# Moving the state-space factors of a later layer from VectorE to GpSimd and to an earlier place

**Trace summary.** The page is one execution under the profiler, slowest core; times in us unless marked ns, Lnnn a source line. Parts: engine busy times, 40 slices in busy tenths (PEclk is TensorE's granted clock), DMA queues, the critical chain, the costliest instruction groups (busy, mean ns, idle before and its releaser), DMA issues.

```text
span 545.9 us, 6926 instructions; the slowest of 8 cores (539.2 to 545.9 us)
## 1 busy us (share of the span) xinstructions
PE 375.3 (69%) x2523; PEld 286.1 (52%) x2523; DVE 354.9 (65%) x848; ACT 192.2 (35%) x375; POOL 195.5 (36%) x160
## 2 busy tenths in 40 slices
PE   1867899997533237899967978899965340572367
PEld 0357899996412223568755745578854110471234
DVE  4774699867899866557993733536743489825444
ACT  1242355443107535145532144246632231002422
POOL 4413466777359300023331059734422005201000
PEclk9995999999856566559987599569995565555559
DMA  7991243000110000898000000000009300000000
GB/s 187 299 303 45 57 133 99 3 2 1 54 41 0 2 0 0 269 300 305 3 0 1 0 1 2 1 0 2 1 1 307 127 0 0 0 0 1 0 0 4
DMA packets 5908, 34.84 MB, mean 64 GB/s; under 512 B 1249, under 2 KB 2066, under 8 KB 5106
## 3 DMA queue, kind: packets, MB, share of 16 engines
q1 hardware_dynamic: 5104, 34.26, 20.4%
q10 hardware_dynamic: 770, 0.13, 0.1%
HBM read 34.25 MB, written 0.03 MB: 63 GB/s over the span
## 4 chain that ended last, share of the span: by engine, by line
PE 47%; DVE 33%; ACT 4%; issue 4%; POOL 2%; DVEq 0%; ACTq 0%; POOLq 0%
PE banks L1520 3%; DVE room L2385 3%; PE banks L776 3%; PE banks L802 3%; PE banks L736 2%; DVE room L2382 2%; PE banks L1541 2%; PE banks L1557 2%; PE banks L1542 2%; PE banks L1543 2%; PE banks L1558 2%; PE banks L1561 2%; PE banks L1775 1%; PE banks L1676 1%; POOL room L466 1%
## 5 line engine op out<-in xcount | busy, mean ns | idle before, releaser
L1354 POOL TENSOR_TENSOR room<-room 128x768 bf16<-128x768 f32 (+1 forms) x24 | 40.7, 1696 | 122.2 <-ACT room L1393 100.3
L1416 DVE TENSOR_REDUCE room<-banks 128x1 f32<-128x512 f32 x64 | 35.2, 586 | 30.0 <-PE banks L1520 29.3
L1392 ACT ACTIVATE room<-banks 128x768 bf16<-128x768 f32 (+1 forms) x32 | 27.7, 864 | 45.7 <-PE banks L1543 44.2
L1541 PE MATMUL banks<-room,ctxT_hi 97*128 97x256 bf16 x104 | 31.8, 305 | 1.0 <-issue 1.0
L466 POOL TENSOR_TENSOR room<-room 128x1792 f32<-128x1792 f32 x7 | 23.5, 3359 | 23.8 <-ACT room L639 23.8
L736 PE MATMUL banks<-room 97*128 97x128 f32 x208 | 27.9, 296 | 5.8 <-issue 4.8
L1542 PE MATMUL banks<-room,ctxT_hi 96*128 96x256 bf16 x104 | 31.8, 306 | 0.0
L1543 PE MATMUL banks<-room,ctxT_lo 96*128 96x256 bf16 x104 | 31.6, 303 | 0.0
L1557 PE MATMUL banks<-room,ctx_hi 128*97 128x256 bf16 x104 | 27.5, 295 | 5.8 <-DVE room L1427 5.8
L736 PEld LDWEIGHTS banks<-room 97*128 97x128 f32 x208 | 27.1, 210 | 6.7 <-issue 6.7
L282 ACT ACTIVATE sd<-mv,eps 64x1 f32<-64x1 f32 (+1 forms) x17 | 5.0, 295 | 71.5 <-DVE mv L258 71.5
(11 more groups left out here) (552 smaller groups left out, 1010.7 us busy)
## 6 DMA issues: line engine op xcount, KB each, us to landing
room<-in_ctx_rows SPq DMA_DIRECT2D x10, 637.0 KB, 11.5
room<-in_moe SPq DMA_DIRECT2D x1, 6144.0 KB, 29.1
room<-in_ctx_T SPq DMA_DIRECT2D x9, 624.0 KB, 6.7
room<-in_moe SPq DMA_DIRECT2D x1, 4100.0 KB, 17.9
room<-in_l1s SPq DMA_DIRECT2D x1, 2048.0 KB, 10.3
room<-in_l1x SPq DMA_DIRECT2D x1, 1920.0 KB, 33.5
room<-in_l2x SPq DMA_DIRECT2D x1, 1920.0 KB, 35.2
room<-in_moe_b SPq DMA_DIRECT2D x1, 1024.0 KB, 19.9
```

Of the source, the lines that this page charges most:

```text
L1354: eng.tensor_tensor(pl[k % 3][:, 0:n, :], pf[k % 2][:, 0:n, :], ph[k % 3][:, 0:n, :], ALU.subtract).then_inc(sem, 1)
L1392: s.activation(ph[k % 3][:, 0:n, :], S_[k % 2][0:KP, 0:n, :], ACT.Exp).then_inc(f["x_ph"].sem, 1)
L1416: v.tensor_reduce(pm[:, u // 4, u % 4:u % 4 + 1], unit_bank(b, u)[:, 0:n], AX.X, ALU.max).then_inc(f["x_red"].sem, 1)
L1541: t.matmul(o, g.cT_hi[0:DC + 1, kk], qh[0:DC + 1, q], start=True, stop=False)
```

**Timings so far.**

| what | before |
|---|---|
| time, median of 3 runs | 546.9 us (545.49 to 565.39) |
| the profiled execution's time | 547.62 us |
| its span on the slowest core | 545.9 us |
| spans of the 8 cores | 539.2 to 545.9 us |
| busy: TensorE / VectorE / ScalarE / GpSimd | 375.3 / 354.9 / 192.2 / 195.5 us |
| chain of waits, by engine | TensorE 47%, VectorE 33%, ScalarE 4%, issue 4%, GpSimd 2% |

**Task.**

```
# fourth layer (the seventh is the same with other weights)
q = (x @ w_q).reshape(B, SQ, N_HEADS, D_HEAD)
k = (cond @ w_k).reshape(B, SKV, N_HEADS, D_HEAD)
v = (cond @ w_v).reshape(B, SKV, N_HEADS, D_HEAD)
attn = jnp.einsum('bqhd,bkhd->bhqk', q, k) * scale
attn = jax.nn.softmax(attn, axis=-1)
out = jnp.einsum('bhqk,bkhd->bqhd', attn, v).reshape(B, SQ, N_HEADS * D_HEAD)
return out @ w_out + b_out
...
# tenth layer, the filter: 128 channels, 64 states, L = 64 positions
dt = jnp.exp(log_dt)
A = A_re + 1j * A_im
C = C_re + 1j * C_im
dtA = dt[:, None] * A
dC = C * (jnp.exp(dtA) - 1.0) / A
powers = jnp.exp(dtA[:, :, None] * jnp.arange(L))
K = 2.0 * jnp.einsum('dn,dnl->dl', dC, powers).real
```

**Modification.** The first five steps (the factor w, and the first column of U) stay on VectorE: step 0 comes right behind the bias of the fourth layer, steps 1 to 4 at its steps k = 0, 1, 2 and 2. The squarings and doublings go to GpSimd: those of V ahead of GpSimd's first low half of that layer, those of U behind its last one, beside the self-attention. The square of a complex number now forms its imaginary part as a product and a sum. The flag that GpSimd's later products waited for is gone, since the factors are now made on the same engine.

```diff
-S4_SLOTS = [3, 6, 7, 10, 10, 11, 12, 14]
+S4_SLOTS = [0, 1, 2, 2]
...
     def pool(e):
+        if layer == 3:
+            g.s4["pool_v"](e)
         start_layer(g, e, layer)
...
         e.wait_ge(f["x_bias"].sem, f["x_bias"](1))
+        if layer == 3:
+            g.s4["dve_steps"](e, 0)
...
                     if slot == k:
-                        g.s4["dve_steps"](e, step)
+                        g.s4["dve_steps"](e, step + 1)
...
         ln1["dve"](e)
-
-        for step in range(len(S4_SLOTS), g.s4["n_steps"]):
-            g.s4["dve_steps"](e, step)
...
-    return dict(sp=nothing, dve=dve, act=act, pe=pe, pool=nothing)
+    def pool(e):
+
+        g.s4["pool_u"](e)
+
+    return dict(sp=nothing, dve=dve, act=act, pe=pe, pool=pool)
...
     def square(ln, v, dst, src):
-        a, b = t1[:, 0, :], t2[:, 0, :]
+        a, b, c = t1[:, 0, :], t2[:, 0, :], t1[:, 1, :]
         v.tensor_tensor(a, src[0], src[0], ALU.mult)
-        ln(v.tensor_tensor(b, src[1], src[1], ALU.mult))
+        v.tensor_tensor(b, src[1], src[1], ALU.mult)
+        ln(v.tensor_tensor(c, src[0], src[1], ALU.mult))
         v.tensor_tensor(dst[0], a, b, ALU.subtract)
-        ln(v.scalar_tensor_tensor(out=dst[1], in0=src[0], scalar=2.0, in1=src[1], op0=ALU.mult, op1=ALU.mult))
+        ln(v.tensor_tensor(dst[1], c, c, ALU.add))
...
             v.tensor_tensor(wr, q["er"], q["cs"], ALU.mult)
-            v.memset(Vr[:, LO - 1, :], 1.0)
-            v.memset(Vi[:, LO - 1, :], 0.0)
-            ln(v.tensor_tensor(wi, q["er"], q["sn"], ALU.mult))
-            v.tensor_copy(Vr[:, LO - 2, :], wr)
-            v.tensor_copy(Vi[:, LO - 2, :], wi)
+            v.tensor_tensor(wi, q["er"], q["sn"], ALU.mult).then_inc(f["s4_factor"].sem, 1)
+            e.wait_ge(f["s4_factor"].sem, f["s4_factor"](1))
...
-            ln(v.tensor_tensor(Ui[:, 0, :], q["er"], q["den"], ALU.mult))
-        elif step == 5:
-            square(ln, v, pw[0], w)
-            ln(extend(ln, v, Vr, Vi, slice(LO - 2, LO), slice(LO - 4, LO - 2), pw[0]))
...
+            v.tensor_tensor(Ui[:, 0, :], q["er"], q["den"], ALU.mult).then_inc(f["s4_first"].sem, 1)
+
+    def pool_v(e):
+
+        p, ln = nc.gpsimd, g.link["pool"]
+        e.wait_ge(f["s4_factor"].sem, f["s4_factor"](1))
+        p.memset(Vr[:, LO - 1, :], 1.0)
+        p.memset(Vi[:, LO - 1, :], 0.0)
+        p.tensor_copy(Vr[:, LO - 2, :], wr)
+        ln(p.tensor_copy(Vi[:, LO - 2, :], wi))
+        square(ln, p, pw[0], (wr, wi))
+        ln(extend(ln, p, Vr, Vi, slice(LO - 2, LO), slice(LO - 4, LO - 2), pw[0]))
+        square(ln, p, pw[1], pw[0])
+        ln(extend(ln, p, Vr, Vi, slice(LO - 4, LO), slice(LO - 8, LO - 4), pw[1]))
+
+    def pool_u(e):
+
+        p, ln = nc.gpsimd, g.link["pool"]
+        e.wait_ge(f["s4_first"].sem, f["s4_first"](1))
+        square(ln, p, pw[0], pw[1])
+        ln(extend(ln, p, Ur, Ui, slice(0, 1), slice(1, 2), pw[0]))
+        square(ln, p, pw[1], pw[0])
+        ln(extend(ln, p, Ur, Ui, slice(0, 2), slice(2, 4), pw[1]))
+        square(ln, p, pw[0], pw[1])
+        ln(extend(ln, p, Ur, Ui, slice(0, 4), slice(4, 8), pw[0]))
 
     def pool(e, free):
 
         p, ln = nc.gpsimd, g.link["pool"]
-        e.wait_ge(f["s4_powers"].sem, f["s4_powers"](1))
         start_layer(g, e, free)
```

More of the change, by code:

```diff
@@ L2084, in s4d_kernel @@
     f = flags(g, s4_pool=1)
-    f = steps(g, f, dve_s4="s4_arg s4_powers", act_s4="s4_dt s4_trig")
+    f = steps(g, f, dve_s4="s4_arg s4_factor s4_first", act_s4="s4_dt s4_trig")
     def act_dt(e):
@@ L2205, in dve_sum @@
         ln(v.tensor_tensor(g.s4k[:, S - 1:S], g.s4k[:, S - 1:S], g.col("skip"), ALU.add))
-    return dict(act_dt=act_dt, dve_angle=dve_angle, act_trig=act_trig, dve_steps=dve_steps, n_steps=10, pool=pool, dve_sum=dve_sum)
+    return dict(act_dt=act_dt, dve_angle=dve_angle, act_trig=act_trig, dve_steps=dve_steps, pool_v=pool_v, pool_u=pool_u, pool=pool, dve_sum=dve_sum)
 def layer_l3_cross(g):
```

**Effect.** Change in run time: +0.51%.

| what | before | changed |
|---|---|---|
| median, 6 executions each | 555.19 us (545.49 to 565.39) | 548.7 us (544.17 to 549.31) |
| ratio to before | | 1.0051, 95% interval 1.0026 to 1.0076 |
| spans of the 8 cores in the profiled execution | 539.2 to 545.9 us | 529.5 to 545.3 us |
| busy on the slowest core: TensorE / VectorE / ScalarE / GpSimd | 375.3 / 354.9 / 192.2 / 195.5 us | 383.9 / 336.5 / 192.6 / 218.8 us |

The ratio sets the two executions of before near 546 us against those of the changed kernel near 549 us, and leaves out the rest as disturbed; which cores these 549 us belong to is the matter of what follows.

The account below looks back on a forecast made before the run. The prediction took VectorE to bound the kernel in the second half of the first cross-attention, its factor steps delaying TensorE. It summed 547 - 11.5 + 1 = 536.5 us, between 531 and 542.

Parts of the forecast that it names:

- VectorE bounds the second half of the first cross-attention: First cross-attention, k = 7 to 15: VectorE's factor steps delay what TensorE waits for; 31.8 us against 23.4 us in the second.
- Removing them gives 11.5 us: First cross-attention, second half: taking the factor steps off VectorE saves at least 8.4 us, up to 12.7 us, taken as 11.5.
- the final sum: Second cross-attention: 4.3 us on its chain between k = 7 and k = 15, which could raise the gain above 8.4 us.
- About 1 us lost by the five early steps: Layer's beginning: five short added VectorE steps, while TensorE runs at half clock and VectorE waits for it, cost about 1 us.
- V on GpSimd takes 12 us: GpSimd before the first low half: V takes about 12 us, from near 222 to near 234, ahead of 236.9.
- U takes 15 us: GpSimd behind the last low half: U takes about 15 us and ends long before the products that need it.
- The feared delay by mutual hindrance: GpSimd's and VectorE's short operations delay each other; V ends some 12 us late, giving 548 us; no separate chance given.
- The two steps taken from the self-attention were hidden: Self-attention: the two steps removed there were hidden behind TensorE, so removing them gives nothing.
- The sum: Whole kernel: 547 us less 11.5 us gained plus 1 us lost gives 536.5 us.

**Why the prediction was right about the layer and wrong about the time.**

The forecast was 536.5 us, between 531 and 542; 548.7 us was measured. **The main cause:** in every execution of the changed kernel behind that time at least one pair of cores ran at a mean granted clock of 0.715 to 0.735, and the slowest core was one of them; where such cores were traced, TensorE was held at 0.81 of the full clock for more than 100 us. In the traces of the changed kernel a core so held ended at 543.1 us on average, one not held at 532.6 us: 10.5 us, more than the change saves. The kernel before meets the same (551.2 against 541.9 us when it was run again). The clocks of its two executions that the ratio counts, at 545.5 and 546.9 us, are not on record, but its executions without a held core took 545.96 to 547.62 us, and none with one took less than 554 us. So 1.005 compares a held kernel with an unheld one. Like against like the change saves 9.3 us of 541.9 us on the average core, 1.7%. Where no core was held, the changed kernel took 538.75 and 539.74 us, some 7.7 us less than the kernel before. On two chips with both kernels run side by side the medians were 543.4 against 557.0 us and 546.65 against 558.1 us. The change is not seen to bring the lower clock on more often: over all executions whose clocks are on record, 42 of 120 cores had a mean granted clock below 0.74, and 72 of 192 with the kernel before. What brings it to a pair of cores stays open.

Point by point:

- *VectorE bounds the second half of the first cross-attention, and its factor steps are what holds TensorE up.* Right, but not the whole of it. On the core that was read TensorE was idle for 5.6 of the 31.8 us from the output product at k = 7 to that at k = 15, and 4.8 us of this was one wait for a copy that stood behind factor steps on VectorE. From the end of that wait on it was granted half clock for 7.9 us, busy without a break, so that the same matmuls took 3.9 us longer; the prediction had no such term. Without the factor steps TensorE is busy throughout at full clock, and that half takes 22.2 us.
- *Removing them gives 11.5 us, by the second cross-attention as the measure.* The mechanism was right, the size too high: 9.5 us on the core that was read, 8.5 us on average (30.7 to 22.2 us, 18 cores of each kernel), and 9.1 us for the whole layer. The forecast let some 3 of the 4.3 us of the final sum count that lies on the chain of the second cross-attention, but TensorE was idle there for only 1.0 of 23.4 us. And the core read was one of the slower sort, as 11 of the 18 were: on the other 7 TensorE came back from half clock sooner, and the same half took only 29.4 to 29.6 us before.
- *About 1 us lost by the five early steps.* No loss is seen. From the layer norm to the output product at k = 7 core 2 took 259.86 - 218.79 = 41.1 us before and 252.94 - 212.37 = 40.6 us after. The stretch also lost the steps that stood at k = 3, 6 and 7 before, so what the five cost by themselves was not measured.
- *V on GpSimd takes 12 us and ends some 3 us before the first low half; U takes 15 us and is in nobody's way.* Right: 11.3 us with 3.7 us to spare, and 14.4 us. The feared delay by mutual hindrance, which would have given 548 us, did not come, although the measured time is close to it: the first low half still waits for ScalarE, not for V.
- *The two steps taken from the self-attention were hidden.* Right: from its layer norm to the next one it takes 22.1 us before and 22.3 us after, on average. With the expert layer behind it there is half a microsecond more: that layer took 17.9 us on most cores and 19.5 us where a second stretch at half clock fell into it, on 4 of 18 cores before and 8 of 18 after.
- *The sum: the slowest core ends 10.5 us earlier.* This is the step that failed. The sum took the clock of the one execution that was profiled before, in which no core was at 0.81, to be the clock of all executions, and so put a held pair of cores at nothing; with the changed kernel it costs the cores it meets 10.5 us, as much as the forecast gain. The spread of the times before, 545.49 to 565.39 us, was on the page and said that something of this size comes and goes. The other miss of the sum is the 11.5 us, which measured 8.5 to 9.5 us.

Of the gain, putting the first steps early gave more than half: with that alone, and all powers still on VectorE, the half from k = 7 to k = 15 took 26.2 us on core 2 (31.8 before, 22.2 with the whole change), and cores without the lower clock ended at 536.2 us on average (541.9 and 532.6).

**What to carry to other kernels.**

When eight cores run and the time is that of the slowest, read a change core by core, and compare only cores whose granted clock ran alike; a change of one or two per cent can vanish behind one pair of cores with another clock. If another stage of the kernel does the same work without the suspected cost, it is a good measure of what removing the cost gives, but take it on several cores, not on the slowest alone, and count how long the engine that waits is idle there, not how long the piece on the chain is. A wait can cost more than its length: here 4.8 us of waiting had TensorE run at half clock behind it, and 3.9 us more were lost. Short dependent work of a busy engine is worth moving to where that engine waits anyway, before another engine is burdened with it.

**What the runs showed of the hardware that was not expected.**

**A third clock for pairs of cores.** In dense stretches TensorE is granted 1.00 on most cores, and 0.81 on some, for 112 to 145 us in all. In the traces it came in pairs, 0 and 1, 2 and 3, 4 and 5 or 6 and 7, and could leave one pair of a die (cores 0 to 3, or 4 to 7) alone: on one chip cores 0 and 1 held it in the first layer while cores 2 and 3 stayed at 1.00. Before it set in on core 5, TensorE was busy there without a break at 1.00 from 240 to 258 us.

The Trainium skill, page "TensorE: Matmul & The Clock Gate", Part 1, tells of a peak-current limiter that takes a whole die to 13/16 of the full clock. The level agrees with the 0.81 here; that a whole die goes together does not, since pairs of one die differed, and the measurement decides.

**VectorE operations that wait behind GpSimd.** Timeline of the changed kernel, core 2, VectorE and GpSimd:

```profile
238.06 1.54 POOL L1354 TENSOR_TENSOR room<-room 128x768 bf16<-128x768 f32 x1 [5.59 <-ACT room L1395]
238.12 1.56 DVE L2165 TENSOR_TENSOR room<-room 128x64 f32<-128x64 f32 x1
239.72 0.23 DVE L2166 TENSOR_TENSOR room<-room 128x64 f32<-128x64 f32 x1
```

Two operations of the same size take 1.56 and 0.23 us; the long one begins just after a GpSimd operation and ends with it. With the first steps alone moved, the 2.22 us piece at 269.42 us on the chain was such a one, beside a GpSimd operation from 269.34 to 271.34 us. In the kernel before, four such pieces of 1.5 to 2.0 us lay on the chain of core 2 between k = 7 and k = 15. So the factor steps cost VectorE more beside the low halves than their own length, and that part of the cost left the chain with them.

The Trainium skill, page "SBUF — State Buffer", section "SBUF: two separate sides", says that a VectorE operation with two inputs in SBUF and a GpSimd operation that reads SBUF lock each other out for the whole instruction. The trace agrees, with the 1.56 against 0.23 us above.
